# Five packed loads in place of three for the input of a pairwise product kernel

## The edit

The input of a core comes in five DRAM tensors in place of two, each packed as its load reads it, and each load is one transfer. Tile 0 comes in features 0 to 6 (with W ahead of them: rows of 2048 bytes), 7 to 22 (4096 bytes) and 23 to 31 (2304 bytes), tile 1 in 0 to 15 and 16 to 31 (4096 bytes each). Before, the rows were of 2304 bytes (packed), of 6144 bytes out of rows of 8192, and of 8192 bytes. The first store has 6 pairs in place of 7, and the second 12 in place of 11. The sum of the bytes is the same.

```diff
--- before.py
+++ after.py
@@ -24,13 +24,19 @@
 LANES = 128
 GROUP = 8
 FIRST_STEPS = (2, 2, 4)
-FIRST_LOAD = 8
-PAIR_CUTS = ((7, 18, 31, 46, 61, 75), ())
+LOAD_CUTS = ((0, 7, 23, 32), (0, 16, 32))
+PAIR_CUTS = ((6, 18, 31, 46, 61, 75), ())
 FEATURE_CUTS = ((3, 4, 5, 6, 8, 11, 15, 20), ())
 TAPER = (62, 56, 50, 45, 40, 36, 32, 29, 26, 24, 24, 24, 24, 24)
 IN_FLIGHT = 2
 ALIGN = 256
+def load_pieces(t):
+    cuts = LOAD_CUTS[min(t, len(LOAD_CUTS) - 1)]
+    return list(zip(cuts, cuts[1:]))
 
 
 def store_cuts(t, F):
@@ -56,26 +62,28 @@
     return chunks
 
 
-def pairwise_interaction_kernel(nc: bass.Bass, x: bass.AP, W_x: bass.AP, out: bass.AP):
-    B, F, E = x.shape
+def pairwise_interaction_kernel(nc: bass.Bass, parts: list[list[bass.AP]], out: bass.AP):
+    B, _, E = out.shape
+    F = LOAD_CUTS[0][-1]
     PAIRS = F * (F - 1) // 2
     TILES = B // LANES
     TWOS = GROUP // 2
     assert B % LANES == 0 and 2 * E == LANES and F % GROUP == 0 and TWOS * LANES == 512
 
-    x_tiles = x.rearrange("(t p) f e -> t p f e", p=LANES)
+    assert PAIRS == out.shape[1]
     out_tiles = out.rearrange("(t p) q e -> t p q e", p=LANES)
 
     cuts = [store_cuts(t, F) for t in range(TILES)]
     chunks = [pair_pieces(F, cuts[t]) for t in range(TILES)]
     chunks_before = [sum(len(chunks[u]) for u in range(t)) for t in range(TILES)]
 
-    loads = [[(0, FIRST_LOAD), (FIRST_LOAD, F)] if t == 0 else [(0, F)] for t in range(TILES)]
+    loads = [load_pieces(t) for t in range(TILES)]
 
     steps = [(0, sum(FIRST_STEPS[:s]), n) for s, n in enumerate(FIRST_STEPS)]
     steps += [(t, f, GROUP) for t in range(TILES) for f in range(0, F, GROUP)][1:]
@@ -139,12 +147,13 @@
 
         @block.sync
         def _(sp):
-            sp.dma_start(W_x_sb[:, 0:1 + FIRST_LOAD, :], W_x).then_inc(x_landed[0][0], 16)
+            start, end = loads[0][0]
+            sp.dma_start(W_x_sb[:, 0:1 + end, :], parts[0][0]).then_inc(x_landed[0][0], 16)
             for t in range(TILES):
                 for n, (start, end) in enumerate(loads[t]):
                     if (t, n) == (0, 0):
                         continue
-                    sp.dma_start(x_sb[t][:, start:end, :], x_tiles[t, :, start:end, :]).then_inc(x_landed[t][n], 16)
+                    sp.dma_start(x_sb[t][:, start:end, :], parts[t][n]).then_inc(x_landed[t][n], 16)
 
             for t in range(TILES):
                 for c in range(len(chunks[t])):
@@ -260,10 +269,10 @@
 
 
 def build_program(nc, rows, F, E):
-    x = nc.dram_tensor("x", (rows, F, E), F32, kind="ExternalInput").ap()
-    W_x = nc.dram_tensor("W_x", (LANES, 1 + FIRST_LOAD, E), F32, kind="ExternalInput").ap()
+    parts = [[nc.dram_tensor(f"x{t}_{n}", (LANES, end - start + ((t, n) == (0, 0)), E), F32, kind="ExternalInput").ap()
+              for n, (start, end) in enumerate(load_pieces(t))] for t in range(rows // LANES)]
     out = nc.dram_tensor("out", (rows, F * (F - 1) // 2, E), F32, kind="ExternalOutput").ap()
-    pairwise_interaction_kernel(nc, x, W_x, out)
+    pairwise_interaction_kernel(nc, parts, out)
 
 
 def kernel(r_x, L0_rec_W):
@@ -280,7 +289,10 @@
     W2 = np.concatenate([W, W], axis=0)[:, None, :]
     inputs = []
     for c in range(CORES):
-        own = np.ascontiguousarray(x[c * rows:(c + 1) * rows])
-        inputs.append({"x": own, "W_x": np.concatenate([W2, own[:LANES, :FIRST_LOAD]], axis=1)})
+        tiles = x[c * rows:(c + 1) * rows].reshape(rows // LANES, LANES, F, E)
+        parts = {f"x{t}_{n}": np.ascontiguousarray(tiles[t][:, start:end])
+                 for t in range(rows // LANES) for n, (start, end) in enumerate(load_pieces(t))}
+        parts["x0_0"] = np.concatenate([W2, parts["x0_0"]], axis=1)
+        inputs.append(parts)
     r = run_bass_kernel_spmd(nc, inputs, core_ids=list(range(CORES)))
     return np.concatenate([r.results[c]["out"] for c in range(CORES)], axis=0)
```

## The computation

```python
# x: (2048, 32, 64) float32, W: (64, 64) float32
i_idx, j_idx = jnp.triu_indices(32, k=1)
xw = jnp.einsum('bfe,ed->bfd', x, W)
return xw[:, i_idx, :] * x[:, j_idx, :]        # (2048, 496, 64)
```

## The kernel as it stood

| what | before |
|---|---|
| median of three runs | 104.81 us |
| the profiled execution's own time | 104.36 us |
| its span (slowest core) | 102.6 us |
| VectorE busy | 71.6 us (70%) |
| TensorE matmuls busy | 24.1 us (23%) |
| ScalarE busy | 11.6 us (11%) |
| DMA, mean rate over the span | 338 GB/s |
| SyncE's waits on VectorE's products, in sum | 43.1 us |
| SyncE's waits on stores (two in flight on tile 1), in sum | 43.0 us |

### Its profile

One profiled execution on the slowest core, in us unless ns is written; L12 is line 12 of the kernel. 1 busy time (PEld: TensorE's weight loads), 2 busy tenths in 40 slices (PEclk: granted clock), 3 DMA queues, 4 the chain that ended last, 5 costly groups with the idle time before them and its releaser, 6 DMA issues.

```text
span 102.6 us, 535 instructions; the slowest of 8 cores (101.7 to 102.6 us)
## 1 busy us (share of the span) xinstructions
PE 24.1 (23%) x160; PEld 20.0 (20%) x160; DVE 71.6 (70%) x77; ACT 11.6 (11%) x29; POOL 0.7 (1%) x6
## 2 busy tenths in 40 slices
PE   0199999999920000000000000000000000000000
PEld 0077888888910000000000000000000000000000
DVE  0049999999999999999999999999994000000000
ACT  5034334443320000000000000000000000000000
POOL 2000000000000000000000000000000000000000
DMA  2999999999999999999999999999998999888994
GB/s 53 317 260 365 418 371 357 329 346 369 369 353 356 371 347 347 334 360 360 357 349 346 353 358 342 355 345 360 346 356 329 351 327 367 330 333 343 350 379 161
DMA packets 4610, 34.66 MB, mean 338 GB/s; under 512 B 512, under 2 KB 640, under 8 KB 2944
## 3 DMA queue, kind: packets, MB, share of 16 engines
q1 hardware_dynamic: 4608, 34.64, 95.0%
HBM read 2.13 MB, written 32.51 MB: 338 GB/s over the span
## 4 chain that ended last, share of the span: by engine, by line
DVE 67%; DMA 6%; issue 2%; DVEq 0%; SPq 0%
DVE products L256 67%; DMA W_x_sb<-x 6%; SPq L142 0%; DVEq L90 0%; DVEq L253 0%; DVEq L243 0%; DVEq L238 0%
## 5 line engine op out<-in xcount | busy, mean ns | idle before, releaser
L256 DVE TENSOR_TENSOR products<-xw_sb,x_sb 128x192 f32<-128x192 f32 (+23 forms) x42 | 36.0, 939 | 0.0
L256 DVE TENSOR_TENSOR products<-xw_sb,W_x_sb 128x896 f32<-128x896 f32 (+27 forms) x30 | 31.1, 1118 | 0.0
L189 PE MATMUL xw_ps<-W_x_sb,xT_sb 64*128 64x64 f32 x124 | 15.4, 425 | 0.0
L189 PEld LDWEIGHTS xw_ps<-W_x_sb,xT_sb 64*128 64x128 f32 x124 | 13.9, 324 | 2.7 <-issue 2.3
L256 DVE TENSOR_TENSOR products<-xw_first,W_x_sb 128x960 f32<-128x960 f32 (+3 forms) x5 | 4.6, 965 | 6.6 <-PE xw_first L189 6.1
L219 ACT COPY xw_sb<-xw_ps 128x256 f32<-128x256 f32 (+2 forms) x18 | 5.3, 346 | 9.6 <-PE xw_ps L189 9.6
L212 ACT COPY xT_sb<-xT_ps 128x512 f32<-128x512 f32 (+2 forms) x10 | 5.0, 501 | 7.6 <-PE xT_ps L175 7.6
L175 PE MATMUL xT_ps<-identity,W_x_sb 128*128 128x128 f32 x16 | 4.7, 433 | 4.5 <-DMA W_x_sb<-W_x 4.5
L175 PE MATMUL xT_ps<-identity,x_sb 128*128 128x128 f32 x16 | 4.5, 431 | 0.0
L175 PEld LDWEIGHTS xT_ps<-identity,W_x_sb 128*128 128x128 f32 x16 | 2.8, 213 | 4.9 <-issue 4.4
L175 PEld LDWEIGHTS xT_ps<-identity,x_sb 128*128 128x128 f32 x16 | 2.9, 216 | 0.5
## 6 DMA issues: line engine op xcount, KB each, us to landing
out<-products SPq DMA_DIRECT2D x2, 2112.0 KB, 12.9
out<-products SPq DMA_DIRECT2D x5, 768.0 KB, 4.3
out<-products SPq DMA_DIRECT2D x1, 2368.0 KB, 12.4
out<-products SPq DMA_DIRECT2D x1, 2240.0 KB, 14.3
out<-products SPq DMA_DIRECT2D x1, 1984.0 KB, 16.8
out<-products SPq DMA_DIRECT2D x1, 1792.0 KB, 18.0
out<-products SPq DMA_DIRECT2D x2, 832.0 KB, 6.3
out<-products SPq DMA_DIRECT2D x1, 1600.0 KB, 9.4
```

The source lines that it names most:

```text
L189: done = nc.tensor.matmul(to, xT_sb[s % 2][rows, m, :], W_sb[rows, :], start=True, stop=True)
L256: last = nc.vector.tensor_tensor(products[:, place:place + n, :], one.to_broadcast([LANES, n, E]), x_sb[t][:, j:j + n, :], ALU.mult)
```

## On the chip

Change in run time: +0.47%.

| | before | after |
|---|---|---|
| median, 22 runs each | 104.68 us | 105.06 us |
| lowest to highest | 104.14 to 105.67 | 104.74 to 106.01 |
| ratio after / before | | 1.0047, 95% interval 1.0029 to 1.0064 |
| the profiled execution's own time | 104.36 us | 105.52 us |
| its span (slowest core, core 2 in both) | 102.6 us | 103.7 us |

The change makes the kernel slower by 0.47% of its time, about 0.5 us, where 0.6 us of gain was forecast. The granted clock is 1.000 on all cores in both profiles.

The account below looks back on a forecast made before the run. The prediction took the kernel as bound by DMA transfers on one queue (95.0% of the span). Its terms summed as 104.81 - 0.6 + 0.05 = 104.26, say 104.2 us, with a range of 103.4 to 105.0 us.

Parts of the forecast that it names:

- That the DMA queue sets the end, and that only the pace of the input can change the time: Whole kernel: one queue's packets take 95.0% of the span; loads pay only by input rate, earlier start or less running dry.
- That the input is read below the pace of the stores, at a cost of 0.88 us: Loads, 4 to 10 us: 270 and 333 GB/s against 353 in mid-run, costing 0.71 + 0.17 = 0.88 us.
- That this slowness came from rows of 6144 bytes out of a pitch of 8192, so that two thirds of it would come back with packed rows: Tile 0's second load, moving from 4 to 7 us: packed rows recover about two thirds of 0.88 us, -0.6 us.
- the term of -0.6 us: Input loads: the gain forecast from packed rows and halved second-tile rows, about two thirds of 0.88 us.
- That shorter rows help: Input loads: rows of 4096 and 2304 bytes and halved second-tile rows were counted within the -0.6 us.
- That two more transfers cost 0.05 us at most: DMA queue: two issues of about 0.4 us hide behind packets; 32 completion writes add +0.05 us at most.
- That a late last piece of tile 0 would leave VectorE waiting and the queue dry: Rival, behind the loads: piece lands about 0.6 us after 7.2 us, giving 105.4 us; chance 0.15 for slower by over 0.5%.

## Afterwards

### Why the prediction was wrong

The kernel moves 34.64 MB through one DMA queue whose packets fill 95% of the span. After the change it took 105.06 us against 104.68 (ratio 1.0047, 1.0029 to 1.0064); forecast were 104.2 us. **The main cause is that the input is read more slowly, not faster, and the packed layout, which was to bring the gain, brings a loss.** In the first 10 us the eight cores read and wrote at 214 GB/s in the mean, before at 241; at the later pace of 353 GB/s that is 0.75 us, of which a little is made up again by 20 us.

Two parts of the change each slow the reading by themselves:

- *The packed layout.* Before, the rows of 6144 bytes of tile 0's second load lay 8192 bytes apart (their pitch in DRAM). With the same rows laid close together, at a pitch of 6144, in the same two tensors and with the same transfers, the kernel took 105.29 us against 104.50 (1.0071, 1.0050 to 1.0092). With a separate tensor and the old pitch it took 104.69 us (1.0017, 0.9988 to 1.0045). The first also moved where in DRAM each row starts, so that pitch and start are not told apart.
- *The cuts.* With five loads in place of three, the new store cuts and the old pitch, the kernel took 105.04 us against 104.56 (1.0032, 1.0012 to 1.0052). Which part of that is the number of transfers, their order or the store cuts' was not separated.

The two do not add up in the time: 0.3% and 0.7% alone, 0.47% together, each known to within about 0.2%. So how the loss of the change is shared between them stays open, the more so as its packed rows are of 4096 and 2304 bytes and not of 6144. That packing has a part in it is shown by the packet records of the changed kernel: 15 slices of 0.275 us in its eight cores with 50 GB/s or less while the input was read, against 3 with the cuts alone and none before.

The prediction step by step:

- *That the DMA queue sets the end, and that only the pace of the input can change the time*: right. The pace of the input fell, by 0.27 MB up to 10 us, and the time rose. In the profiled pair core 2 lost more (0.34 MB, 1.0 us at 353 GB/s; its span grew by 1.1 us), but it won some of that back by 40 us and lost as much again from 60 to 80 us, where one other core did so too; no run ties that to the change.
- *That the input is read below the pace of the stores, at a cost of 0.88 us*: right as a reading of the windows (270 and 333 GB/s against 353).
- *That this slowness came from rows of 6144 bytes out of a pitch of 8192, so that two thirds of it would come back with packed rows*: this is the step that failed. Nothing in the profile tied the slowness to the layout of these rows, so the term of -0.6 us stood on a guess, and in its place packing cost 0.7% (about 0.7 us) when it was tried alone. The profile of the kernel before already spoke against it. Of core 2's bytes from 4 to 7 us, 0.49 MB were this load's and 0.30 MB were tile 1's, whose rows lie without gaps; and the packets of tile 1 (382 ns in the mean, 309 in the median) and of the packed first load (129 and 93) stalled too. Median load packets were fast before and after (6144 bytes in 244 ns, 4096 in 159: about 400 GB/s on 16 engines). The loss is in a minority of packets that take 0.3 to 1 us and more, many at once. Packed rows have more of the long ones: of the 1024 packets of 6144 bytes, 10 took over 1 us before, 98 with the pitch alone changed, and 39 with a tensor of their own at the old pitch. Packing the second load also slowed tile 1's load, itself untouched, from 382 to 422 ns a packet.
- *That shorter rows help*: they did not. With tile 1 read in rows of 2048 bytes, 384 rows more in one transfer, the kernel took 104.77 us against 104.59 (1.0012, 0.9988 to 1.0036).
- *That two more transfers cost 0.05 us at most*: not borne out. Together with the new store cuts they cost 0.3% of the time, about 0.3 us.
- *That a late last piece of tile 0 would leave VectorE waiting and the queue dry*, the rival: did not happen. VectorE went on at 7.26 us, before at 7.2, and the share from 7 to 10 us was 0.99.

In the arrival of the input the last load ended 8.32 us after the queue's first packet before, 8.56 with the cuts alone, 8.77 with the pitch alone, and 9.22 with the change. But with the same packed loads out of one tensor it was 8.83 us, so a sum that comes out within some tenths of a microsecond here may be luck.

The Trainium skill, *DMA: Bandwidth & Descriptors*, section *Latency and other measured facts*, tells of copies between DRAM tensors that run more slowly where the row pitch is a large power of two (512 KiB and up), and advises: "Pad the row pitch by a few KiB (+4 KiB restored full rate; +192 B did not), or lay tiles out contiguously". In this case's runs contiguous rows did not help: 8192 bytes was the faster pitch, contiguous rows at 6144 the slower one (1.0071). These pitches are at least 64 times smaller than the page's, and the measurement decides for them.

What stays open is the mechanism below the layout. The worst stalls hit all the packets that a core has under way together, and they come while the input is read. Of some 3000 store packets in the 3 us after the loads none took over 0.32 us, before or after the change. That points to the reading side in DRAM, but does not show it. Other pitches and starting places were not tried, nor were fewer cores at once, so neither a collision of addresses nor one of cores is shown.

### What to carry to other kernels

A stretch in which the DMA engines are full and the rate is low says that packets stall there; it does not say why. Before a layout is changed for it, compare the packets' median with their mean: a fast median with a mean 45% above it (244 and 354 ns here) means scattered stalls, which neither packed nor shorter rows cured in this kernel. Then look at the other loads: if loads that already have the new layout stall too, the layout is hardly the reason. Packing rows that were already thousands of bytes long is not free of risk: try the pitch alone first, in the tensor that is there.

### What the runs showed of the hardware

- **Rows of 6144 bytes were read more slowly at a pitch of 6144 than at one of 8192.** With as many rows and bytes in the same tensors it cost 0.7% of the kernel's time, and 98 of 1024 packets took over 1 us in place of 10. The starting places of the rows moved with the pitch.
- **All the packets that a core has under way can stop together for up to a microsecond while the input is read.** In core 3 of the changed kernel 16 packets were under way from 4.3 to 5.3 us, and none began or ended. In the eight cores there were 15 slices of 0.275 us with 50 GB/s or less, 11 with the pitch alone changed, and none in the kernel before.
- **A transfer to 32 partitions runs at about half pace.** With tile 1 loaded in four transfers of 32 partitions, the median packet of 8192 bytes took 581 ns in place of 309, and the kernel 1.6% longer. The Trainium skill, *SBUF — State Buffer*, section *Door 1: The DMA port swizzle*, says that DMA bandwidth depends on how many of the 16 ports the partitions reach, and by its formula partitions 0 to 31 reach 8 of them, and so does each of the other three quarters. A pace of one half agrees with the 581 ns.
